# Recomputing a broadcast on TensorE in place of a DMA, and moving a small state copy from VectorE to ScalarE

## The diff under test

- Stage A: all eight rounds get the broadcast of cum from `z` matmuls on TensorE, issued for the next round between `rkT(n + 1)` and the products `o`, into a bank of the ring. DVE and ACT read it from PSUM. The tile ZR, the third product of the cumulative sums, its copy cumT, the store to DRAM and the broadcast loads go.
- Stage C: the copy of the last column into hs moves from DVE (after the scan, ahead of the product) to ACT (ahead of the exp that overwrites the bank), and ACT then waits for its own copy before the exp.
- The last unit of stage B: the evacuation of x_proj and the first two dt products come one step later in their queues.
- GpSimd now reports at the second meeting of the engines too, and the wait for the fourth store of xnd[0] stands at the end of SyncE's stage B and no longer in stage C.

```diff
--- before.py
+++ after.py
@@ -81,11 +81,10 @@
         fld = nc.dram_tensor("fld", [NCH, P, 1024], F32, kind="Internal").ap()
         s_stage = sem("s_stage")
 
-        def meet(e, k, says=True):
-
-            if says:
-                e.drain().then_inc(s_stage, 1)
-            e.wait_ge(s_stage, 5 * k - (k == 2))
+        def meet(e, k):
+
+            e.drain().then_inc(s_stage, 1)
+            e.wait_ge(s_stage, 5 * k)
 
 
 
@@ -131,8 +130,6 @@
         ui = sbt("ui", [P, 8])
         sf = sbt("sf", [P, NT])
         rows = [sbt(f"rows{i}", [P, 2, D]) for i in range(3)]
-        cumT = sbt("cumT", [64, P])
-        ZR = [sbt(f"ZR{h}", [P, 4, P]) for h in range(2)]
         a_end = at[0]
         at[0] = bot
         WB = [[sbt("W1h0", [P, 2, 1024], FR), sbt("W1l0", [P, 2, 1024], FR), sbt("W2h0", [P, 8, D], FR), sbt("W2l0", [P, 8, D], FR)]]
@@ -150,7 +147,7 @@
             sem(n) for n in ("s_const", "s_bn", "s_var", "s_std", "s_ln", "s_tp", "s_xnt", "s_sq"))
         s_rec = sem("s_rec")
         a_pe = Count(sem("a_pe"), ["cum"])
-        a_dve = Count(sem("a_dve"), ["r2z", "r2i", "zt", "rnmax0", "rn0", "e1", "beta", "nbeta", "l0", "l1", "soft", "g0", "g1", "cum", "tl", "cumT", "bec"])
+        a_dve = Count(sem("a_dve"), ["r2z", "r2i", "zt", "rnmax0", "rn0", "e1", "beta", "nbeta", "l0", "l1", "soft", "g0", "g1", "cum", "tl", "bec"])
         a_rn = Count(sem("a_rn"), ["max", "rec"])
         s_rnq = sem("s_rnq")
         a_act = Count(sem("a_act"), ["rn0", "e", "ab", "abe", "abl", "al", "ec", "ced", "tail"])
@@ -179,7 +176,7 @@
 
 
         order = ["kq", "P1", "t1", "D1", "v", "P2", "t2", "D2", "wkT", "P3", "t3", "D3", "wkS", "P4", "t4", "D4",
-                 "P5", "t5", "D5", "P6", "t6", "T6", "vn", "rkT'", "o", "kk'", "S", "MT'"]
+                 "P5", "t5", "D5", "P6", "t6", "T6", "vn", "rkT'", "z'", "o", "kk'", "S", "MT'"]
         g_pe = [Chunks(sem(f"g_pe{h}"), ["rkT", "z", "kk", "MT"], order) for h in range(2)]
         g_dve = [Chunks(sem(f"g_dve{h}"), ["rk", "zz", "mx", "mn", "M", "D0", "D"],
                         ["iT", "P1", "D1", "vs", "P2", "D2", "P3", "D3", "R", "P4", "D4", "P5", "D5", "P6", "T6", "rk'", "vnt",
@@ -188,8 +185,6 @@
                         ["t1", "t2", "wk", "t3", "t4", "t5", "t6", "vn", "rc'", "rT'", "E'", "ez'", "o", "ET'", "MT'"]) for h in range(2)]
         g_pool = [Chunks(sem(f"g_pool{h}"), ["Esel", "Ea", "ETsel", "rkdT"], ["Esel'", "Ea'", "ETsel'", "rkdT'"]) for h in range(2)]
         s_y, s_res = sem("s_y"), sem("s_res")
-        s_zr = sem("s_zr")
-        cumd = nc.dram_tensor("cumd", [64, P], F32, kind="Internal").ap()
         s_chi, s_clo, s_cnt, s_any, s_tot, s_totp, s_flag = (sem(n) for n in ("s_chi", "s_clo", "s_cnt", "s_any", "s_tot", "s_totp", "s_flag"))
 
 
@@ -278,22 +273,8 @@
             for q in range(8):
                 e.wait_ge(s_ln, 4 * q + 4)
                 e.dma_start(xrow[:, 4 * q:4 * q + 4, :], XS[:, 4 * q:4 * q + 4, :]).then_inc(s_row, 16)
-            def sums(n):
-
-                for h in range(2):
-                    if n > 1:
-                        e.wait_ge(*g_dve[h].at("zz", n - 1))
-                        e.wait_ge(*g_act[h].at("ez", n - 1))
-                    e.dma_start(ZR[h][:], cumd.rearrange("(b n h) t -> n h b t", b=4, n=8)[n, h].rearrange("(o b) t -> o b t", o=1).to_broadcast([P, 4, P])).then_inc(s_zr, 16)
-
             e.wait_ge(*a_dve.at("zt"))
-            e.wait_ge(*a_dve.at("cumT"))
-            e.dma_start(cumd, cumT[:]).then_inc(s_zr, 16)
-            e.wait_ge(s_zr, 16)
-            sums(1)
             for n in range(NSEQ):
-                if 1 <= n < NSEQ - 1:
-                    sums(n + 1)
                 if n == 2:
                     for q in range(3):
                         e.wait_ge(s_row, 16 * 8)
@@ -479,7 +460,6 @@
             e.tensor_copy(sm["cum"][:], pb[6][:, 0:64].rearrange("p (n h) -> p n h", h=2)).then_inc(a_dve.sem, 1)
             e.wait_ge(*a_dve.at("cum"))
             e.tensor_tensor(sm["tl"][:], pb[6][:, 64:128].rearrange("p (n h) -> p n h", h=2), sm["cum"][:], ALU.subtract).then_inc(a_dve.sem, 1)
-            e.tensor_copy(cumT[:], pb[6][0:64, 128:256]).then_inc(a_dve.sem, 1)
             e.wait_ge(*a_act.at("ec"))
             e.tensor_tensor(sm["bec"][:], sm["nbeta"][:], sm["ec"][:], ALU.mult).then_inc(a_dve.sem, 1)
             m0 = mask[:, 0:1, :].to_broadcast([P, 4, P])
@@ -491,11 +471,8 @@
             def decay(n):
                 for h in range(2):
                     W = TB[h]
-                    if n:
-                        e.wait_ge(s_zr, 16 + 32 * n)
-                    else:
-                        e.wait_ge(*g_pe[h].at("z", 0))
-                    e.tensor_tensor(W["Pm"][:], ZR[h][:] if n else four(gbank("z", 0, h)), bc(sm["cum"], n, h), ALU.subtract).then_inc(g_dve[h].sem, 1)
+                    e.wait_ge(*g_pe[h].at("z", n))
+                    e.tensor_tensor(W["Pm"][:], four(gbank("z", n, h)), bc(sm["cum"], n, h), ALU.subtract).then_inc(g_dve[h].sem, 1)
                     if n:
                         e.wait_ge(*g_pool[h].at("Ea", n - 1))
                     e.wait_ge(*g_dve[h].at("zz", n))
@@ -729,7 +706,7 @@
             e.activation(sm["ab"][:], sm["ab"][:], ACT.Ln, bias=1.0).then_inc(a_act.sem, 1)
             e.wait_ge(s_wa, 64)
             e.activation(al[:, 0:2], al[:, 0:2], ACT.Exp).then_inc(a_act.sem, 1)
-            e.wait_ge(*a_dve.at("cumT"))
+            e.wait_ge(*a_dve.at("tl"))
             e.activation(sm["ec"][:], pb[6][:, 0:64].rearrange("p (n h) -> p n h", h=2), ACT.Exp).then_inc(a_act.sem, 1)
             e.activation(sm["ced"][:], pb[6][:, 64:128].rearrange("p (n h) -> p n h", h=2), ACT.Exp).then_inc(a_act.sem, 1)
             e.activation(sm["tail"][:], sm["tl"][:], ACT.Exp).then_inc(a_act.sem, 1)
@@ -747,7 +724,7 @@
                     if n:
                         e.wait_ge(*g_pool[h].at("rkdT", n - 1))
                     e.wait_ge(*g_dve[h].at("zz", n))
-                    e.activation(TB[h]["ez"][:], ZR[h][:] if n else four(gbank("z", 0, h)), ACT.Exp).then_inc(g_act[h].sem, 1)
+                    e.activation(TB[h]["ez"][:], four(gbank("z", n, h)), ACT.Exp).then_inc(g_act[h].sem, 1)
 
             def copy(name, n, bank, to):
                 for h in range(2):
@@ -889,8 +866,7 @@
             logits(7)
             e.wait_ge(*a_dve.at("g1"))
             e.matmul(pb[6][:, 0:64], utri[:], sm["g"][:].rearrange("p n h -> p (n h)"), start=True, stop=True)
-            e.matmul(pb[6][:, 64:128], ones[:], sm["g"][:].rearrange("p n h -> p (n h)"), start=True, stop=True)
-            e.matmul(pb[6][0:64, 128:256], sm["g"][:].rearrange("p n h -> p (n h)"), utri[:], start=True, stop=True).then_inc(a_pe.sem, 1)
+            e.matmul(pb[6][:, 64:128], ones[:], sm["g"][:].rearrange("p n h -> p (n h)"), start=True, stop=True).then_inc(a_pe.sem, 1)
             e.wait_ge(s_const, 26)
             z(0)
             for h in range(2):
@@ -948,6 +924,7 @@
                     product("vn", n, h, W["DT"], W["vsc"])
                 if n + 1 < NSEQ:
                     rkT(n + 1)
+                    z(n + 1)
                 for h in range(2):
                     W, bk = TB[h], gbank("o", n, h)
                     e.wait_ge(*gfree("o", n, h))
@@ -1015,8 +992,8 @@
         LAG = 2
         LB = NU + NB - 1
 
-        front_pe = {**{(LB - 4 + c, 3): [("in", 0, c)] for c in range(4)}, (LB, 5): [("xp", 0, 0)], (LB, 6): [("dt", 0, 0), ("dt", 0, 1)]}
-        front_act = {**{(LB - 4 + c, 4): [("in", 0, c)] for c in range(4)}, **{(LB - 3 + c, 3): [("si1", 0, c)] for c in range(4)}, (LB, 5): [("xp", 0, 0)]}
+        front_pe = {**{(LB - 4 + c, 3): [("in", 0, c)] for c in range(4)}, (LB, 5): [("xp", 0, 0)], (LB, 7): [("dt", 0, 0), ("dt", 0, 1)]}
+        front_act = {**{(LB - 4 + c, 4): [("in", 0, c)] for c in range(4)}, **{(LB - 3 + c, 3): [("si1", 0, c)] for c in range(4)}, (LB, 6): [("xp", 0, 0)]}
         front_dve = {**{(LB - 4 + c, 5): [("cva", 0, c)] for c in range(4)}, **{(LB - 3 + c, 2): [("cvb", 0, c)] for c in range(4)}}
 
         def turned_halves(q):
@@ -1116,7 +1093,7 @@
                     if k == 0:
                         sp_front(e, "rows")
             e.wait_ge(s_x2, 16 * (NB - 1))
-            e.wait_ge(s_xnd[0], 48)
+            e.wait_ge(s_xnd[0], 64)
             e.wait_ge(s_xnd[1], 48)
 
         def pool_units(e):
@@ -1696,8 +1673,7 @@
                     e.wait_ge(f_xt, 2 * NB)
                     e.dma_start(xnd[NB - 1], xt[1][:]).then_inc(s_xnd[1], 16)
                     e.wait_ge(s_x2, 16 * NB)
-                    for k in range(2):
-                        e.wait_ge(s_xnd[k], 64)
+                    e.wait_ge(s_xnd[1], 64)
                 elif kind == "y" and i == 1:
                     if blk:
                         e.wait_ge(s_out, 16 * blk)
@@ -1815,8 +1791,6 @@
                         if c == 0:
                             e.wait_ge(s_cl[n % 3], 16 * (n // 3 + 1))
```

(7 more changed lines are left out.)

## The computation

```python
# layer 0: two heads, chunks in time; log_decay comes from a softplus
cum = cumsum(log_decay, -1)
L_mask = tril(exp(tril(cum[..., :, None] - cum[..., None, :])))
M = tril(-(wk_scaled @ wk.T) * L_mask, -1)
A = solve_triangular(eye - M, eye)
intra = tril(rk @ wk.T * L_mask, -1)
rk_decay = rk * exp(cum)[..., None]
for each chunk:
    v_new = A @ v_scaled - A @ wk_dec @ S
    o = rk_decay @ S + intra @ v_new
    S = exp(cum[-1]) * S + wk_pos @ v_new

# layer 1: scan over time, 512 channels with 16 states each
dt = softplus(dt_r @ dt_proj_w.T + dt_proj_b)
a = exp(dt[..., None] * A)
u = dt[..., None] * Bv * xs[..., None]
h[t] = a[t] * h[t-1] + u[t]
y = sum over states of h * C, + xs * D_skip
```

## Baseline

| | before |
|---|---|
| time, median of 3 runs | 2803.67 us (2803.14 to 2805.11) |
| time of the profiled execution | 2803.67 us, span 2801.9 us, mean granted clock 0.96 |
| TensorE busy | 2532.3 us (90%) |
| VectorE busy | 1974.3 us (70%) |
| ScalarE busy | 1662.8 us (59%) |
| GpSimd busy | 1187.3 us (42%) |

### One profiled run, no edit

How to read it: one execution, slowest core, us unless ns; L and a number is a source line. 1 busy time by engine, 2 the same in 40 slices (tenths; PEclk the granted TensorE clock), 3 DMA queues, 4 the chain that set the end, 5 groups by cost and what they waited for, 6 DMA issues and landing times.

```text
span 2801.9 us, 40990 instructions
## 1 busy us (share of the span) xinstructions
PE 2532.3 (90%) x14724; PEld 2088.8 (75%) x14724; DVE 1974.3 (70%) x3028; ACT 1662.8 (59%) x2586; POOL 1187.3 (42%) x758
## 2 busy tenths in 40 slices
PE   6999989999999997996997988979979889899797
PEld 5989889899999996884666766657666666676676
DVE  6776656566666664677858768688687686886877
ACT  5555444444444443666675776676666766766664
POOL 2225553000000005315646656566556655565675
PEclk9999999999999998998999999999999989999998
DMA  4564453444444434524544544455445445454553
GB/s 145 200 207 136 146 165 129 140 142 142 142 141 141 142 126 134 164 84 151 188 145 141 175 159 152 150 166 175 142 143 196 156 153 158 154 167 148 158 177 124
DMA packets 229610, 427.60 MB, mean 153 GB/s; under 512 B 24898, under 2 KB 112642, under 8 KB 229395
## 3 DMA queue, kind: packets, MB, share of 16 engines
q1 hardware_dynamic: 223250, 407.98, 44.7%
q0 software_dynamic: 6144, 16.79, 1.8%
HBM read 347.58 MB, written 77.10 MB: 152 GB/s over the span
## 4 chain that ended last, share of the span: by engine, by line
PE 62%; DVE 14%; ACT 11%; issue 8%; POOL 2%; DMA 1%; another core or an unknown queue 1%; DVEq 0%; POOLq 0%; SPq 0%; ACTq 0%
PE pb L1350 12%; PE pb L1328 12%; DVE pb L1814 7%; PE pb L820 6%; PE pb L2123 5%; PE pb L2118 4%; PE pb L2042 3%; PE pb L2017 3%; ACT L1945 2%; PE pb L2033 2%; DVE UU L1820 2%; PE pb L2061 2%; ACT pb L1945 2%; PE pb L2086 2%; PE pb L812 2%
## 5 line engine op out<-in xcount | busy, mean ns | idle before, releaser
L1746 POOL TENSOR_TENSOR UU<-dx,BB 128x1024 f32<-128x1024 f32 x256 | 609.0, 2393 | 438.8 <-PE pb L2017 438.1
L1945 ACT ACTIVATE pb<-dt,al 128x512 f32<-128x512 f32 x512 | 341.5, 686 | 188.1 <-DVE UU L1820 186.9
L1814 DVE TENSOR_TENSOR_SCAN pb<-pb,hs,UU 128x512 f32<-128x512 f32 x256 | 328.6, 1284 | 106.4 <-ACT pb L1945 91.5
L1814 DVE TENSOR_TENSOR_SCAN pb<-pb,UU 128x512 f32<-128x512 f32 x256 | 313.0, 1223 | 125.4 <-ACT pb L1945 119.2
L1255 DVE TENSOR_TENSOR HL<-HF,HH 128x512 fp32r<-128x512 f32 x248 | 171.6, 692 | 300.3 <-ACT HH L1170 275.9
L1166 ACT ACTIVATE HF<-pb,BU 128x512 f32<-128x512 f32 x248 | 171.0, 689 | 347.3 <-PE pb L1328 318.4
L1820 DVE TENSOR_TENSOR UU<-pb,CC 128x512 f32<-128x512 f32 x512 | 351.4, 686 | 26.8 <-DMA CC<-bcd 9.2
L2118 PE MATMUL pb<-HAh,WH 128*128 128x512 f32 x1024 | 276.0, 409 | 29.3 <-ACT HAh L1983 21.9
L1129 POOL DMA_INDIRECT ya<-yg,sl x32 | 35.7, 1115 | 624.2 <-DMA yg<-YO 562.7
L2017 PEld LDWEIGHTS pb<-ident,UU 128*128 128x128 f32 x2048 | 240.7, 144 | 76.6 <-issue 48.6
L1350 PE MATMUL pb<-W2h,HH 128*128 128x256 f32 x992 | 287.7, 290 | 5.7 <-issue 5.7
(11 more groups left out here) (301 smaller groups left out, 5267.5 us busy)
## 6 DMA issues: line engine op xcount, KB each, us to landing
WH<-fhd SPq DMA_DIRECT2D x176, 512.0 KB, 3.3
BB<-bcd SPq DMA_DIRECT2D x256, 256.0 KB, 4.6
CC<-bcd SPq DMA_DIRECT2D x256, 256.0 KB, 4.8
raw<-in_w1a SPq DMA_DIRECT2D x23, 1024.0 KB, 5.0
raw<-in_w2a SPq DMA_DIRECT2D x23, 1024.0 KB, 7.7
xg<-zt SPq DMA_DIRECT2D x23, 512.0 KB, 6.1
TM<-xg SPq DMA_DIRECT2D x23, 512.0 KB, 8.7
yg<-YO SPq DMA_DIRECT2D x23, 512.0 KB, 3.1
```

What stands on the lines that cost most here:

```text
L1746: e.tensor_tensor(ubuf(n)[:], dx[p][:], BB[n % 4][:].rearrange("p (a m) -> p a m", a=1).to_broadcast([P, 2, 512]), ALU.mult).then_inc(p_u. ...
L1814: e.tensor_tensor_scan(h_[:], h_[:], uu[:, c, :], first, ALU.mult, ALU.add).then_inc(v_sc.sem, 1)
L1945: e.activation(abank(n, c)[:], dt[p][:, c, :], ACT.Exp, scale=al1[:, 2 * p + c, s:s + 1]).then_inc(c_a.sem, 1)
```

## Measured

Run time went up by 1.1%.

The changed kernel is slower: 2833.4 us (median, 2830.1 to 2839.8) against 2803.5 us (2803.1 to 2805.1), a ratio of 1.0112 with a 95% interval of 1.0093 to 1.0132, or 26 to 37 us. The profiled execution took 2828.7 us, its span is 2826.9 us, so the traces explain 25.0 us of it. The forecast was 2815 us.

A forecast was written before the change was run, and what follows sets the result against it. TensorE was taken to bound stage A, and neither TensorE, DVE nor ACT alone to bound stage C. Stage A's +9 us and a net of about +3 us on 2803.7 us gave about 2815 us, range 2805 to 2827.

The forecast's parts named there:

- The added TensorE work of the first stage: Stage A: z products in seven later rounds, 12.6 us of matmuls, partly absorbed by waits; +9 us.
- VectorE's relief: Stage C: DVE loses 256 copies of 0.158 us; a quarter of its 40 us comes back, -10 us.
- ScalarE's load: Stage C: ACT gains 256 copies of 0.23 us, 59 us in all; about a quarter on the path, +14 us.
- The meeting: Second meeting, one more engine: with the scan's shifted front and the earlier wait for stores, within 1 us.
- The way that was named to a faster kernel: Stage A's additions vanish in waits (+4), stage C pays only for DVE's work (-10): 2797 us; chance of faster 0.09.

## Afterwards

### Why the prediction was wrong

The main cause of the slowdown is the small copy on ScalarE. With the copy moved from VectorE to ScalarE alone the kernel took 1.0045 (1.0027 to 1.0062) of the time before, and its scan stage, from the first scan to the start of the last, took 1508.0 us in place of 1491.7 us (1490.8 to 1493.0 us in four kernels whose scan stage is unchanged). The whole change took 1.0112 (1.0093 to 1.0132), and its scan stage 1506.5 us.

**The added TensorE work of the first stage**, the matmuls that broadcast the sum cum in each round, was forecast at +9 us: 12.6 us of matmuls, of which some was to vanish in waits. The size came out. With that part alone the ratio was 1.0024 (1.0010 to 1.0038), and the stage's rounds took 399.2 us, where six kernels without it took 388.8 to 394.6 us, 391.4 us in the mean. The matmuls themselves cost more than the 1.8 us a round that was assumed: in the changed kernel two of the seven rounds met the lower clock level and took 3.3 and 3.2 us, which makes 15.5 us in all. That the stage still came out near +9 us means that more of them vanished than was assumed, which is partly luck.

**VectorE's relief** was forecast at -10 us: a quarter of 40 us, as the chain of waits carried a quarter of the scans' and products' time. The size came out near: with the copies taken out altogether (the odd blocks then start from zeros, a wrong state) the scan stage took 1483.2 us, -8.5 us, and the kernel 0.9982 (0.9965 to 0.9999) of the time before. The way there was not. The copy's 158 ns overlapped with what follows it, as VectorE's timeline of the kernel before shows (start, duration):

```profile
1285.05 1.22 DVE L1814 TENSOR_TENSOR_SCAN pb<-pb,UU 128x512 f32<-128x512 f32 x1
1286.37 0.16 DVE L1819 COPY hs<-pb 128x1 f32<-128x1 f32 x1
1286.45 0.68 DVE L1820 TENSOR_TENSOR UU<-pb,CC 128x512 f32<-128x512 f32 x1
1287.04 1.22 DVE L1814 TENSOR_TENSOR_SCAN pb<-pb,UU 128x512 f32<-128x512 f32 x1
```

The scans start 1.99 us apart; in the kernel after, without the copy, they start 1.92 us apart (1296.85 and 1298.77 us). So 0.07 us a scan went, 18 us in all, and 8.5 us of them, nearly half, reached the end.

**ScalarE's load** was forecast at +14 us: 256 copies of 0.23 us, of which a quarter on the path. This is the term that failed: with VectorE's relief it was to leave +4 us for the moved copy, and the moved copy alone cost 16.3 us in the scan stage, 8 to 17 us by the ratio. ScalarE's timeline of the kernel after, at a scan of an even block; the last brackets hold the idle time before a row and what ended it:

```profile
1730.99 0.17 ACT L1920 ACTIVATE hs<-pb 128x1 f32<-128x1 f32 x1 [2.69 <-DVE UU L1794]
1731.20 0.69 ACT L1922 ACTIVATE pb<-dt,al 128x512 f32<-128x512 f32 x1
1731.82 1.13 ACT L1941 ACTIVATE HAh<-tg 128x512 fp32r<-128x512 f32 x2
1732.86 0.16 ACT L1920 ACTIVATE hs<-pb 128x1 f32<-128x1 f32 x1
1733.06 0.69 ACT L1922 ACTIVATE pb<-dt,al 128x512 f32<-128x512 f32 x1
```

Each copy puts the exp back by 0.20 to 0.21 us, 54 us in all, so the price of one was near the forecast. But the copies cost 24.8 us by the traces (16.3 us net, with the relief of 8.5 us added back, if the two effects simply add), 46% of their time and not a quarter. By the ratios of the same two kernels it is about 18 us (11 to 25 us), a third. The share that ScalarE had on the chain before was not the share of what was added. The idle time says where it comes out: with the copy moved alone, VectorE waited for the exps of the even blocks 148.2 us in place of 119.2 us, for those of the odd blocks 88.5 us in place of 91.5 us.

Why the share was higher is open. The copy stands where the exp has just become possible, behind the wait for VectorE's product, which is a likely reason. A kernel with as many one-element copies ahead of that wait, VectorE's copies kept, does not prove it: its scan stage took 1502.9 us, only +11.2 us, but in a profiled execution 9 us shorter than its median, and its ratio was 1.0065 (1.0045 to 1.0085), no less than that of the moved copy. TensorE's clock may carry a part as well: with the copy moved TensorE was busy 1328 us in the scan stage at a granted clock of 0.94, in the four kernels with that stage unchanged 1312 to 1320 us at 0.95, and in the one with the copies ahead of the wait 1319 us at 0.95.

**The meeting** of the engines ahead of the scan stage was put, with two other small parts, within 1 us. That failed too. The chain of waits of the kernel after at this place (start, duration, what):

```profile
1285.47 1.27 POOL dx L1727
1286.74 6.54 POOLq L86
1293.28 0.02 issue
1293.30 1.06 ACT XBh L1927
```

and of the kernel before, where GpSimd did not report:

```profile
1280.86 0.06 SPq L87
1280.92 0.02 issue
1280.94 1.06 ACT XBh L1950
```

TensorE, VectorE and ScalarE had ended their work by 1286.0 us and GpSimd its own by 1288.0 us; they all stood still until GpSimd's drain ran out at 1293.3 us. With GpSimd's drain and report alone put in, the last expert matmul and the first scan lay 15.3 us apart in place of 10.0 us, and with the earlier wait for the store added they lay 15.3 us apart as well. So the drain costs 5.3 us at this place. At the kernel's end 2.2 us come back, since GpSimd's last drain then takes 2.45 us in place of 7.68 us and no longer ends last; 3.1 us remain. The traces show this; the ratio of the kernel with GpSimd's report alone (1.0010, 0.9989 to 1.0031) is too wide to show it by itself, and with the store's wait added it was 1.0013 (1.0000 to 1.0025).

**The sum.** The forecast's terms were +9, -10, +14 and about 0, which make +13 us and were taken as +12 us; the traces of the experiments give +8, -8.5, +24.8 and +3.1, 27 us, against 30 us between the medians (26 to 37 us). That the two agree so well is partly luck: the single ratios add up to 1.0082, 23 us, with wide intervals, and of the 25.0 us between the two profiled executions 5.4 us lie in the expert stage, where the other kernels, none of them changed there, took as long as the changed one. The later x_proj and dt steps were not tried alone. The way that was named to a faster kernel, stage A's additions vanishing and stage C paying for VectorE's work alone, did not come about in either half.

### What to carry to other kernels

A small operation moved to an engine with idle time is not priced by that engine's average share on the chain of waits: here 256 copies of 0.21 us cost a third to a half of their time, and the share had been a quarter. Find the wait in front of the operation and what becomes possible the moment that wait ends; if the operation delays just that, weigh its whole time (54 us here) beside the share. Put it alone into the kernel before, where that can be done, as the net of two opposed terms is easily wrong when both are taken from shares. An engine that joins a meeting brings its drain with it; read the drain in the trace (it may be there already, at another meeting or at the kernel's end) before calling the cost nothing.

### What the runs showed of the hardware

**GpSimd's drain is long.** The drains of the meeting's line in the kernel after, shortest, median and longest in ns, of two on each engine:

```profile
L86 POOLq DRAIN  x2: 7239/8556/9873, 493.1 to 1286.0; - x2
L86 ACTq DRAIN  x2: 627/958/1289, 499.0 to 1284.3; - x2
L86 DVEq DRAIN  x2: 184/806/1427, 504.8 to 1284.6; - x2
```

The second one on GpSimd began at 1286.0 us and ended at 1293.3 us, 5.3 us after the end of GpSimd's last product at 1287.96 us. The first took 9.87 us and lay off the path: the kernel before had it too, and it could have been read there. The length is not fixed: GpSimd's drain at the kernel's end took 7.68 us in the five kernels where GpSimd did not drain at the second meeting, and 2.45 us in the three where it did. So these 5.2 us were spent once, at the first drain behind the expert stage; what they consist of no run shows.

**A one-element operation of ScalarE costs its fixed time.** The copy from PSUM took 159 ns in the median, the one from SBUF 187 ns. The Trainium skill, "ScalarE: Activation LUTs", section "What ACT_TABLE_LOAD costs", gives 186 ns + 0.833 ns for each element of a row for an activation with immediate scale and bias; by that the copy from SBUF would take 187 ns, and the trace agrees. For the copy from PSUM the measurement was 28 ns lower.

**The z products met a fallen clock in two rounds.** TensorE had waited 2.04 us for DVE ahead of the transposes in front of them (kernel after, idle time in brackets, then the granted clock of that stretch):

```profile
159.49 1.51 PE L789 MATMUL pb<-ident,rk 128*128 128x128 f32 x8 [2.04 <-DVE rk L409]
160.80 3.37 PE L810 MATMUL pb<-utri,sm_g 128*128 128x128 f32 x16
...
215.60 1.95 PE L810 MATMUL pb<-utri,sm_g 128*128 128x128 f32 x16
...
160.80:164.00 3.20, 3.20 (x17) 3.20 (x17) 1.55 (x3) 1.99 (x4) 0.00 (x0) 0.54 0.14 48
```

At 215.60 us the same 16 instructions took 1.95 us, at 160.80 us 3.37 us, with a granted clock of 0.54 in that stretch, nearly all at the 1.2 GHz level; a second round (at 102.58 us, 3.46 us) was like it. The Trainium skill, "TensorE: Matmul & The Clock Gate", section "What's actually happening", says that the slow level is the default and that activity lifts it; the trace agrees in that the slow stretch followed idle time and the next one, 164 to 166 us, was at 1.00. Idle time of that length did not always do it: with the z products alone, TensorE waited 2.05 us for the same tile ahead of the first such round and then did it at 1.00, in 1.80 us; the second such round was slow there too.
